# Six transformer blocks in one launch: each stage takes the next norm's statistics sequence by sequence

### Which function is being tuned?

```python
x = x + rope_attention(layernorm(x))                       # 16 heads of 64; its own layernorm follows the outer one
x = x + cross_attention(ctx, layernorm(x), mask)           # latents normed again, 375 context rows per sequence normed too
x = x + kronecker_experts(layernorm(x))                    # 64 experts, top 2, two layers with GELU between
x = x + scaled_attention(layernorm(x))                     # 16 heads of 16, no weights
x = x + cross_attention_queries(layernorm(x), ctx, ctx)    # softmax over the queries
x = x + attention_over_sequences_and_experts(layernorm(x))

def layernorm(x):      # without gamma and beta
    mu = mean(x, -1); var = mean((x - mu) ** 2, -1)
    return (x - mu) * rsqrt(var + 1e-5)
```

### What does the change do?

The stage that loads is merged into the rotary stage: sequence 0 of `x` comes first, then the columns, the first third of the weights, the other sequences, the rest. Each stage takes the statistics of a sequence for the next stage's norm as soon as that sequence is added to the stream, and GpSimd takes its root; the last sequence's (in the Kronecker stage the last two) are taken at the start of the next stage. The statistics of the first three context blocks of the cross stage are taken in the rotary stage. Five small tables of the Kronecker stage and one mask of the scaled stage are loaded behind the cross stage's tables, during the rotary stage. The stage of cross-attention queries keeps its batch at the start.

```diff
+BEFORE = {"rope": 0, "cross": B, "kron": 2 * B, "scaled": 3 * B, "mha": 4 * B}
+def take_statistics(dve, env, n, b, scale, add):
+    dve.bn_stats(env.next_stats[:, b, :], env.x[:, b, :]).then_inc(env.s_next_stats, 1)
+    dve.wait_ge(env.s_next_stats, 2 * n + 1)
+    dve.bn_aggr(env.next_mv[:, b, 0:2], env.next_stats[:, b, :]).then_inc(env.s_next_stats, 1)
+    dve.wait_ge(env.s_next_stats, 2 * n + 2)
+    dve.tensor_scalar(env.next_mv[:, b, 2:3], env.next_mv[:, b, 1:2], scale, add, ALU.mult, ALU.add)\
+        .then_inc(env.s_next_var, 1)
+def inverse_roots(pool, env, n, which):
+    count = len(range(B)[which])
+    pool.wait_ge(env.s_next_var, n + 1)
+    pool.tensor_tensor(env.next_mv[:, which, 3], env.next_mv[:, which, 2], env.minus_half[0:T, 0:count], ALU.pow)\
+        .then_inc(env.s_next_rstd, count)
...
 # rotary stage, transfers
+            sp.dma_start(env.x[:, 0, :], x[0]).then_inc(first_in, 16)
+            sp.dma_start(env.columns[:], columns).then_inc(columns_in, 16)
+            weights(0)
             sp.dma_start(cs[:], cos).then_inc(loaded, 16)
             sp.dma_start(sn[:], sin).then_inc(loaded, 16)
+            sp.dma_start(env.x[:, 1:B, :], x.rearrange("b s d -> s b d")[:, 1:B, :]).then_inc(x_in, 16)
+            weights(1)
+            weights(2)
             sp.dma_start(wo[:], w_out.rearrange("(k p) n -> p k n", p=128)).then_inc(wo_loaded, 16)
             ahead.issue(sp)
+            ahead_more.issue(sp)
+            own.issue(sp)
...
 # rotary stage, GpSimd, section b (n = b + 1), after the rotated adds
+                    if n == 0 and i == 1:
+                        inverse_roots(pool, env, 1, slice(1, 2))
+                if n == 0:
+                    inverse_roots(pool, env, B - 1, slice(2, B))
+                if b >= 1:
+                    inverse_roots(pool, env, BEFORE["cross"] + b - 1, slice(b - 1, b))
...
 # rotary stage, VectorE
-            norm_columns(dve, mv, stats, lambda k: env.x[:, k, :], B, T, s_stats, s_var, 1.0 + EPS, EPS * EPS)
-            dve.wait_ge(s_rstd, 1)
+            dve.wait_ge(first_in, 16)
+            take_statistics(dve, env, 0, 0, 1.0 + EPS, EPS * EPS)
             normalise(0)
...
                 if build:
                     rotate(n, 0)
                     rotate(n, 1)
+                if n == 0:
+                    dve.wait_ge(x_in, 16)
+                    take_statistics(dve, env, 1, 1, 1.0 + EPS, EPS * EPS)
...
                     keep_PT(b, 1)
+                if n == 0:
+                    for c in range(2, B):
+                        take_statistics(dve, env, c, c, 1.0 + EPS, EPS * EPS)
                 if n + 1 < B:
                     normalise(n + 1)
                 if heads_too:
                     keep_o(b, 1)
+                if b >= 1:
+                    ring.wait_read(dve, ("out", b - 1), 0)
+                    take_statistics(dve, env, BEFORE["cross"] + b - 1, b - 1, 1.0 + EPS, EPS * EPS)
+                if b == 5:
+                    dve.wait_ge(ahead.loaded, ahead.all)
+                    norm_columns(dve, env.ctx_mv, env.ctx_stats, lambda k: ahead["ctx"][:, k, :], C // CT, CT,
+                                 env.s_ctx_stats, env.s_ctx_var, 1.0, EPS)
...
 # cross stage, VectorE: at the end of step 1 of a section, behind the residual add; and the stage's start
+                        if b < B - 1:
+                            dve.wait_ge(s_res, b + 1)
+                            take_statistics(dve, env, BEFORE["kron"] + b, b, 1.0, EPS)
...
-            dve.wait_ge(s_rstd, 1)
             normalise(0, (0, 0))
+            take_statistics(dve, env, BEFORE["cross"] + B - 1, B - 1, 1.0 + EPS, EPS * EPS)
             dve.wait_ge(ahead.loaded, ahead.all)
-            norm_columns(dve, mv, stats, lambda k: rows_in[:, k, :], NT, CT, s_stats, s_var, 1.0, EPS)
-            dve.wait_ge(s_rstd, 2)
...
 # cross stage, GpSimd: behind the root of the first key tile
+                    if tail and m == 0:
+                        b = seq[0] * 2 + seq[1] - 1
+                        inverse_roots(pool, env, BEFORE["kron"] + b, slice(b, b + 1))
...
 # Kronecker stage, VectorE
-            norm_columns(dve, mv, stats, lambda k: env.x[:, k, :], B, T, s_stats, s_var, 1.0, EPS)
-            dve.wait_ge(s_rstd, 1)
...
+            normalise(0)
+            normalise(1)
+            take_statistics(dve, env, BEFORE["kron"] + B - 1, B - 1, 1.0, EPS)
+            for b in range(2, B):
+                normalise(b)
+            dve.wait_ge(ahead.loaded, ahead.all)
...
 # Kronecker stage, VectorE: in add(u), behind the two adds
+                for i, b in enumerate((u, u + 4)):
+                    if u < 3:
+                        ring.wait_read(dve, ("back", b), 0)
+                        take_statistics(dve, env, BEFORE["scaled"] + 2 * u + i, b, 1.0, EPS)
...
 # Kronecker stage, GpSimd: behind the copies of results u
+                if u >= 1:
+                    inverse_roots(pool, env, BEFORE["scaled"] + 2 * u - 1, slice(u - 1, B, 4))
+                    pool.wait_ge(env.s_next_rstd, BEFORE["scaled"] + 2 * u)
...
 # scaled stage, VectorE
+            normalise(0)
+            dve.wait_ge(own.loaded, own.all)
+            dve.tensor_reduce(own2[:], own["features"][:].rearrange("p (a h) -> p h a", h=2), AX.X, ALU.add).then_inc(s_own, 1)
...
-            norm_columns(dve, mv, stats, lambda k: env.x[:, k, :], B, T, s_stats, s_var, 1.0, EPS)
-            dve.wait_ge(s_rstd, 1)
-            normalise(0)
             normalise(1)
             dve.wait_ge(s_scaled, 2)
             mask_keys(0)
+            for i, b in enumerate((3, 7)):
+                take_statistics(dve, env, BEFORE["scaled"] + 6 + i, b, 1.0, EPS)
```

More of the change, by code:

```diff
@@ L112, in __init__ @@
             ctx.enter_context(nc.semaphore(f"next_{n}")) for n in ("stats", "var", "rstd"))
+        self.ctx_stats = ctx.enter_context(nc.sbuf_tensor("context_stats", [CT, C // CT, 6], F32))
+        self.ctx_mv = ctx.enter_context(nc.sbuf_tensor("context_mean_var", [CT, C // CT, 4], F32))
+        self.s_ctx_stats, self.s_ctx_var, self.s_ctx_rstd = (
+            ctx.enter_context(nc.semaphore(f"context_{n}")) for n in ("stats", "var", "rstd"))
         self.slots = nc.dram_tensor("slots", (2 * B * T, D), F32).ap()
@@ L221, in norm_columns, with phase_self_attention_rope @@
     dve.tensor_scalar(mv[0:rows, 0:n, 2], mv[0:rows, 0:n, 1], scale, add, ALU.mult, ALU.add).then_inc(s_var, 1)
-def phase_self_attention_rope(nc, env, w_qkv, w_out, cos, sin, ahead):
+def phase_self_attention_rope(nc, env, x, columns, w_qkv, w_out, cos, sin, ahead, ahead_more, own):
     ctx = ExitStack()
@@ L251, in phase_self_attention_rope @@
         w_loaded = [sem(f"w_{part}_loaded") for part in "qkv"]
-        s_stats, s_var, s_rstd, s_xn = sem("stats"), sem("var"), sem("rstd"), sem("xn")
+        first_in, x_in, columns_in, zeroed, s_ident = (sem(n) for n in ("first_in", "x_in", "columns_in", "zeroed", "ident"))
+        s_half, s_xn = sem("half"), sem("xn")
         s_rot, s_max, s_bias, s_rec, s_div = sem("rotated"), sem("max"), sem("bias"), sem("rec"), sem("divided")
@@ L282, in _, with weights @@
         def _(sp):
+            def weights(i):
+                part = slice(i * H * DH, (i + 1) * H * DH)
+                sp.dma_start(wq[:, :, part], w_qkv.rearrange("(k p) n -> p k n", p=128)[:, :, part])\
+                    .then_inc(w_loaded[i], 16)
+            sp.dma_start(env.x[:, 0, :], x[0]).then_inc(first_in, 16)
+            sp.dma_start(env.columns[:], columns).then_inc(columns_in, 16)
+            weights(0)
             sp.dma_start(cs[:], cos).then_inc(loaded, 16)
             sp.dma_start(sn[:], sin).then_inc(loaded, 16)
[L285 to L288, removed]
+            sp.dma_start(env.x[:, 1:B, :], x.rearrange("b s d -> s b d")[:, 1:B, :]).then_inc(x_in, 16)
+            weights(1)
+            weights(2)
             sp.dma_start(wo[:], w_out.rearrange("(k p) n -> p k n", p=128)).then_inc(wo_loaded, 16)
             ahead.issue(sp)
+            ahead_more.issue(sp)
+            own.issue(sp)
             sp.wait_ge(wo_loaded, 16)
@@ L294, in _, with add_rotated @@
         def _(pool):
[L295 to L301, removed]
+            pool.memset(env.minus_half[:], -0.5).then_inc(s_half, 1)
+            pool.memset(env.ident[:], 0.0).then_inc(zeroed, 1)
+            pool.wait_ge(zeroed, 1)
+            pool.affine_select(out=env.ident[:], in_=env.ident[:], compare_op=ALU.not_equal, fill=1.0,
+                               base=0, pattern=[[-1, 128]], channel_multiplier=1).then_inc(s_ident, 1)
+            pool.wait_ge(s_half, 1)
+            inverse_roots(pool, env, 0, slice(0, 1))
+            def add_rotated(n, i):
+                j = ROTATED[i]
+                ring.wait_read(pool, ("qkv", n, j), 0)
+                part = qk[n % 2][:, j * 512:(j + 1) * 512]
+                pool.tensor_tensor(part, part, rot[i % 2][:], ALU.add).then_inc(s_rot, 1)
+            for b in range(-1, B):
```

(91 more changed lines are left out.)

56 lines of the change are left out of this document (13 added, 43 removed).

### What does the profiler show before the change?

The page is one execution under the profiler, slowest core; times in us unless marked ns, Lnnn a source line. Parts: engine busy times, 40 slices in busy tenths (PEclk is TensorE's granted clock), DMA queues, the critical chain, the costliest instruction groups (busy, mean ns, idle before and its releaser), DMA issues. The chain is left out here.

```text
span 1347.7 us, 27749 instructions
## 1 busy us (share of the span) xinstructions
PE 1158.4 (86%) x10990; PEld 818.9 (61%) x10990; DVE 844.4 (63%) x2160; ACT 609.5 (45%) x1838; POOL 259.9 (19%) x297
## 2 busy tenths in 40 slices
PE   5999968899999999999998598884988787697692
PEld 2566543465666665656667597873765555466592
DVE  3766646476767676767677367335766888756225
ACT  2454423354545454545455264222555788532000
POOL 2312212322212121212210100012011212211403
PEclk9999998799999999999999699975588999698696
DMA  6600000000000000000000420002102000092212
GB/s 200 185 1 1 1 1 0 1 1 1 1 0 1 1 1 1 1 1 1 1 1 2 166 111 19 2 4 70 63 9 95 2 1 2 3 382 91 71 64 65
DMA packets 32507, 54.86 MB, mean 41 GB/s; under 512 B 3231, under 2 KB 27292, under 8 KB 31372
## 3 DMA queue, kind: packets, MB, share of 16 engines
q1 hardware_dynamic: 30684, 50.34, 10.8%
q0 software_dynamic: 768, 1.84, 0.5%
q10 hardware_dynamic: 928, 0.92, 0.2%
HBM read 48.50 MB, written 4.59 MB: 39 GB/s over the span
## 5 line engine op out<-in xcount | busy, mean ns | idle before, releaser
L679 POOL TENSOR_TENSOR cross_rms<-cross_rms,minus_half 125x16 f32<-125x16 f32 (+1 forms) x40 | 116.0, 2899 | 382.6 <-DVE cross_rms L852 382.6
L891 PE MATMUL psum<-cross_w_kv,cross_xT 128*125 128x512 f32 x384 | 173.3, 595 | 0.0
L713 ACT ACTIVATE cross_P<-cross_P,cross_row_min 112x487 f32<-112x487 f32 x128 | 88.6, 693 | 108.0 <-DVE cross_row_min L807 107.9
L891 PEld LDWEIGHTS psum<-cross_w_kv,cross_xT 128*125 128x125 f32 x384 | 68.7, 189 | 70.8 <-issue 70.8
L823 DVE TENSOR_TENSOR cross_kn<-cross_kn,cross_rms 125x512 f32<-125x512 f32 (+1 forms) x80 | 51.8, 689 | 79.3 <-POOL cross_rms L679 79.3
L449 PE MATMUL psum<-rope_w_qkv,rope_xT 128*112 128x512 f32 x192 | 90.3, 608 | 0.9 <-ACT rope_xT L337 0.9
L1850 ACT ACTIVATE over_P<-psum,over_minus_max 125x112 f32<-125x112 f32 x256 | 86.4, 372 | 0.0
L911 PEld LDWEIGHTS psum<-cross_kT,cross_qT 64*112 64x112 f32 x1024 | 59.5, 175 | 41.6 <-issue 38.8
L845 DVE COPY cross_kn<-psum 125x512 f32<-125x512 f32 (+1 forms) x80 | 54.3, 689 | 45.4 <-ACT cross_squares L737 45.4
L807 DVE CUSTOM_DVE_ANT_0 cross_P<-psum,cross_mask_bias 112x487 f32<-112x487 f32 x128 | 79.5, 656 | 0.3 <-issue 0.3
L737 ACT ACTIVATE cross_squares<-psum 125x512 f32<-125x512 f32 (+1 forms) x80 | 47.9, 598 | 67.7 <-PE psum L891 67.7
(11 more groups left out here) (323 smaller groups left out, 2437.5 us busy)
## 6 DMA issues: line engine op xcount, KB each, us to landing
moe_w<-in_w SPq DMA_DIRECT2D x10, 1024.0 KB, 11.3
moe_more_w<-in_w SPq DMA_DIRECT2D x6, 1024.0 KB, 12.4
rope_w_qkv<-in_L_attn_w_qkv SPq DMA_DIRECT2D x3, 1024.0 KB, 7.2
cross_ctx<-in_ctx SPq DMA_DIRECT2D x1, 3000.0 KB
over_ctx<-in_ctx SPq DMA_DIRECT2D x1, 3000.0 KB
cross_w_kv<-in_L_xattn_Wkv SPq DMA_DIRECT2D x1, 2048.0 KB
kron_b_up_then_router<-in_B_up SPq DMA_DIRECT2D x1, 2048.0 KB, 10.1
kron_a_up_then_a_down<-in_A_up SPq DMA_DIRECT2D x1, 2048.0 KB, 14.8
```

The source lines that it names most:

```text
L679: pool.tensor_tensor(ssq[0:n, m, 1, :], ssq[0:n, m, 0, :], env.minus_half[0:n, 0:H], ALU.pow).then_inc(s_rms, 1)
L713: act.activation(P[u % 4][:], P[u % 4][:], ACT.Exp, bias=low[:, u:u + 1], scale=-1.0, accum_out=sums[:, u:u + 1]).then_inc(s_exp, 1)
L891: last = pe.matmul(out[0:n, :], turned(m, seq)[:, k, 0:n], w[:, k, j * 512:(j + 1) * 512], start=k == 0, stop=k == KC - 1)
```

### What were the times without the change?

| | |
|---|---|
| median of 3 runs | 1337.89 us |
| profiled execution: its own time | 1349.53 us |
| profiled execution: span | 1347.7 us |
| TensorE busy | 1158.4 us, 86% |
| VectorE busy | 844.4 us, 63% |
| ScalarE busy | 609.5 us, 45% |
| GpSimd busy | 259.9 us, 19% |
| mean granted TensorE clock | 0.901 |

### What was predicted before the run?

TensorE was taken to bound the kernel over most of its span, but to be idle where the change acts. Terms of 5 + 8 + 9 + 3 - 3 - 3 = 19 us saved gave 1319 us, range 1312 to 1329.

### What happened to the run time?

Faster: a run takes 1.5% less time than it did.

The kernel after takes 1317.58 us, the median of 4 runs (1312.80 to 1328.45), beside 1337.08 us for the kernel before (4 runs): ratio 0.9848, 95% interval 0.9804 to 0.9891, or 14.6 to 26.2 us less.

The account below looks back on a forecast made before the run.

Parts of the forecast that it names:

- The three heads: Starts of the cross, Kronecker and scaled stages: removing TensorE's idle time there saves 5, 8 and about 9 us.
- the Kronecker head: Start of the Kronecker stage: router products 3.73 us late for the tables, after a batch; both gone saves 8 us.
- The start: Rotary stage: loading one sequence first brings the first projection from 14.44 to about 9; six sequences' statistics leave 3 us saved.
- The cost of a statistic: VectorE at the start: one sequence's statistic, aggregation and last small operation estimated at 0.75 us, six at 4.5 us.
- the last groups of the Kronecker stage: Pairs of statistics stand in VectorE's queue ahead of work TensorE waits for: about 3 us back.
- the rotary and cross sections: TensorE is the bound there and hides most of 14 statistics: 3 us back.
- the strongest way to a slower kernel: Some 14 sections: VectorE and GpSimd delayed 2.4 us each, 34 against 22 saved, 1350 us; slower by over 1%: 0.03.

### Why was the prediction right, and where its steps missed?

**The main cause** of the 19.5 us (1337.08 to 1317.58; interval 14.6 to 26.2) is that three stages no longer begin with idle time. TensorE waited 6.70 us at the cross head and waits 1.47; from the begin of the Kronecker stage to its first router product it was 12.77 us and is 3.94; from the last add to the scaled stage's first masked keys it was 10.84 and is 2.60. Put back together, batch of statistics and late tables give a kernel of 1338.42 us, ratio 0.9997 to the kernel before, though the merged start is still in it. Runs differ by their granted clock, but the gain does not come from chance there: on a line of time against mean clock through 38 runs of the kernel before, the change lies 15.3 us lower at equal clock, and the kernel with both put back 1.8.

**The three heads.** The prediction took 5, 8 and 9 us for them, from the idle time in front of TensorE's first instruction of each stage; the traces give 5.2, 8.8 and 8.2. The mechanism was right: a stage begins when the one ahead has ended, so whatever stands in series at its head is on the path.

**Two causes beside each other.** For the Kronecker head the prediction counted the batch and the tables' landing as one sum, since the kernel before showed only 3.73 us of waiting for the tables. In the changed kernel the tables put back cost 7.6 us there and the batch put back 5.0; both together cost 7.8, and 8.8 in the kernel before. So of its 12.77 us, removing the batch without the late tables left 11.58 and the other way round 8.98. In whole runs the two undone singly cost 10.8 us (tables and mask, 0.9929 of the kernel before) and 13.0 us (three batches, 0.9945); at equal clock 8.4 and 7.5, and both together 13.5. The forecast held because the change removed both.

**The start: the step that missed.** The prediction had the first projection move from 14.44 to about 9 and the first section with it, and took 3 us for what the statistics of six sequences would leave of that; sequence 1's transpose moved by 1.0 us (28.42 to 27.43). The cost of a statistic was right, 0.74 us against an estimate of 0.75. What failed is that the section would move along: the first projection began at 7.80, but after four products TensorE came to the keys, whose third of the weights stood behind the other sequences, and went on at 14.26 after 2.70 us of waiting. The next twelve products then took 6.88 us, against 5.61 in the kernel before, since they ran 0.85 us apart until 17.5 and only then 0.43, as the kernel before did from 18.7 on. VectorE was through with the rotations 2.5 us earlier, not 5, and spent 4.5 us on six statistics, for which TensorE waited 1.31 us. The size of this miss is loose: in four other kernels with the same start the twelve products took 5.40 to 8.00 us and the transpose came at 25.46, 27.51, 27.62 and 28.15, so 0.3 to 3.0 us ahead of the kernel before. With the separate loading stage put back the transpose came 1.9 us later than in the change, and the kernel took 1321.80 us (0.9872 of the kernel before, against 0.9848), which the intervals can't tell from no difference.

**What the statistics cost inside the stages.** The prediction took 3 us for the last groups of the Kronecker stage and 3 for the rotary and cross sections. The first measured 2.3 us (5.94 to 8.22): VectorE reaches the last results 1.5 us later behind a pair of statistics, and the rest is a second pair ahead of the last adds. The second measured 0.9 us in the last section of the cross stage, and nothing in its other sections or in the rotary stage. A kernel without any of these statistics took 1316.62 us, 2.0 us less by the ratios and 3.2 at equal clock. So the strongest way to a slower kernel that the prediction named, statistics and roots delaying VectorE and GpSimd by 2.4 us in each of 14 sections, did not come: seven sections of the cross stage took 501.8 us with them and as much without, so the time is to spare there.

**What the prediction did not have.** After 6.7 to 6.8 us of idle time the cross stage's first eight products took 6.58 us at a granted 0.56 in the kernel before, 5.62 at 0.65 with the batches put back and 5.60 at 0.60 with batches and tables put back, so partly at the lower of the clock's two levels, 1.2 and 2.4 GHz; after 1.47 us they took 3.69 in all four kernels, at 1.00 in the change. That is 2.9 us more gained. The Trainium skill, "TensorE: Matmul & The Clock Gate", section "Part 1: The HAM clock gate", calls the throttled state the default that activity releases; these rows agree.

The terms by the traces: 1.0 + 5.2 + 2.9 + 8.8 + 8.2 - 2.3 - 0.9 = 22.9 us, against 19.5 timed (14.6 to 26.2) and 19 forecast. That the saving came within 0.5 us of the forecast is in part luck: it overrated the start by 2 us and the cost inside the stages by 2.8, and left out 2.9 us of clock at the cross head. Nor do the terms hold all: up to the scaled stage's first masked keys the two profiles differ by 20.0 us, since other stretches ran slower in the change's profile, among them the last output projections of the rotary and the cross stage, by 1.5 and 1.9 us. The 10.5 us by which the scaled stage behind its head differs in the two profiles (70.0 at a granted 0.64, 59.5 at 0.82) is not in this sum: with it the medians would differ by over 30 us. Over seven kernels this stretch took 59.5 to 70.0 us and went with its granted clock, from 0.82 to 0.64; whether a longer head lowers it stays open.

### What carries over to other kernels?

Where stages follow one another on one core, look at each stage's head by itself: idle time there counts in full, however low an engine's share of the span is. If two things stand beside each other at a head, the profile shows only what the longer adds; price each by undoing the other, and remove both or expect less (here 1.2 or 3.8 us in place of 8.8). Small work that is moved into the stage before is free where its engine has time to spare, and costs much of its length where it stands in an in-order queue ahead of the last results (2.3 us for two pairs of statistics of 1.5 us each).

### What did the runs show of the hardware?

- A transfer of 1 KB took 9.3 us from issue to landing when it stood behind one of 2 MB (10.2 us) in the same queue, while 256 KB issued ahead of both took 2.6 us. The Trainium skill, "DMA: Bandwidth & Descriptors", section "Queues, rings and completion order", says that on each DMA engine descriptors are consumed in ring order; the order of these landings agrees.
- Granting of the clock came and went at the stages' ends too: the last output projection of the rotary stage, the same 16 products, took 3.71 us in the profile before and 5.19 in that of the change, that of the cross stage 3.68 and 5.55. In the change and the five kernels made from it the first took 5.08 to 5.93, while the second took 3.68 in four of these six. What lowers the clock there stays open.
- GpSimd's power took 0.55 us for one column of 112 rows and 1.65 for eight, so eight single columns cost 4.4 us in place of 1.65. It did not show here: GpSimd is idle for 80% of the span, and VectorE waited for a single column's root once, 0.8 us at the start.
